# Ternary copies, first-tile slots, first-stage order and GpSimd's diagonals moved in an eight-core selective-scan kernel

## What was changed

- TensorE and ScalarE: the ternary blocks and copies get other pairs and steps, all four now keyed on the global pair or step.
- The slots of dt, delta, du and reach for the second tile are now tables of their own; the seed of the row statistics goes from step 10 to 6.
- First stage: silu 1 and tap 3 stand ahead of the absolute values of W; the exponential of A_log stands ahead of the copy of B.
- GpSimd: two diagonals, not three, ahead of drive 0, one each behind drives 0 and 1; the first gate product moves from group 8 to group 9, and three of ScalarE's sigmoid stages move with it.

```diff
@@ -53,7 +53,7 @@
 RESIDUAL_AT = (9, 13)
 ROWS_ORDER = (("b", 1), ("c", 0), ("b", 2), ("b", 3), ("c", 1), ("c", 2), ("c", 3))
 RSTD_AT = 3
-POOL_GATE_AT = (8, 12)
+POOL_GATE_AT = (9, 12)
 
 FRONT_PARTS = {"w_in0": KM * P, "taps": ET * DC, "conv_bias": ET, "ctx0": KM * (DC - 1 + BEFORE),
                "ctx1": KM * (DC - 1 + OWN), "w_in1": KM * P,
@@ -69,21 +69,23 @@
 FAR = 1e30
 
 
-ACT_SLOT = {"exponent": 6, "logarithm": 7, "own_delta": 11, "copy_duT": 14}
+ACT_SLOT = {"absolute": 6, "exponent": 6, "logarithm": 7, "own_delta": 11, "copy_duT": 14}
 DVE_SLOT = {"log_max": 7, "delta": 8, "du": 9, "reach": 9, "take_y": 14, "last_take_y": 12}
 
-ACT_FIRST = {"own_delta": 3, "seed": 10, "ternary": {2: 0, 5: 1, 10: 2, 15: 3}}
-SIGMOID_AT = {19: (0, 0), 20: (0, 1), 22: (0, 2), 24: (0, 3), 34: (1, 0), 36: (1, 1), 38: (1, 2), 40: (1, 3)}
-DVE_FIRST = {"stats": 3}
-PE_FIRST = {"ternary": {1: (1, (0, 1)), 2: (1, (2, 3)), 3: (2, (0, 1)), 4: (2, (2, 3)), 5: (3, (0, 1)),
-                        6: (3, (2, 3))}}
+ACT_FIRST = {"absolute": 7, "exponent": 7, "logarithm": 8, "own_delta": 14, "copy_duT": 15}
+OWN_DELTA_FIRST, SEED_FIRST = 3, 6
+TERNARY_AT = {4: 0, 9: 1, 12: 2, 16: 3}
+SIGMOID_AT = {19: (0, 0), 21: (0, 1), 25: (0, 2), 27: (0, 3), 34: (1, 0), 36: (1, 1), 38: (1, 2), 40: (1, 3)}
+DVE_FIRST = {"log_max": 8, "delta": 9, "du": 10, "reach": 10}
+STATS_FIRST = 3
+TERNARY_BLOCKS = {3: (1, (0, 1)), 4: (1, (2, 3)), 5: (2, (0, 1, 2, 3)), 6: (3, (0, 1)), 7: (3, (2, 3))}
 
 HALVED = 1
 TAP_ORDER = (*((e, half, k) for e in range(HALVED) for half in range(2) for k in range(1, DC)),
              (1, 0, 1), (1, 0, 2), (1, 0, 3), (2, 0, 1), (2, 0, 2), (3, 0, 1), (2, 0, 3), (3, 0, 2), (3, 0, 3))
 KEEP_WARM_AT = {NP: 3, 2 * NP: 3}
 PE_SLOT = {"project_dt": 2, "turn_du": 7}
-FIRST_PROJECT_DT = 3
+PE_FIRST = {"project_dt": 2, "turn_du": 6}
 FEED_AT = (27, 31)
 
 
@@ -398,8 +400,8 @@
             pool.tensor_scalar(neg_mean_w[:], row_sum[:], -1.0 / DI, None, ALU.mult).then_inc(s_neg_mean, 1)
             pool.wait_ge(s_b_copied, 1)
             pool.wait_ge(s_mask, 1)
-            for g in range(NG - 1):
-                diagonal(g)
+            diagonal(0)
+            diagonal(1)
             for group in range(GROUPS + WEIGHT_LAG):
                 if group == RSTD_AT:
                     gate_rstd()
@@ -407,8 +409,8 @@
                     make_gate(POOL_GATE_AT.index(group))
                 if group < GROUPS:
                     make_drive(group)
-                if group == 0:
-                    diagonal(NG - 1)
+                if group < NG - 2:
+                    diagonal(group + 2)
                 if group >= WEIGHT_LAG:
                     weight(group - WEIGHT_LAG)
                 if group in RESIDUAL_AT:
@@ -544,9 +546,9 @@
             tap(1)
             silu_u(0)
             tap(2)
-            absolute(0)
             silu_u(1)
             tap(3)
+            absolute(0)
             absolute(1)
             silu_u(2)
             absolute(2)
@@ -556,14 +558,13 @@
             act.wait_ge(s_x_proj, 1)
             act.wait_ge(s_fill, 3)
             act.activation(x_dbl[0:2 * DS + DR, :], proj[0:2 * DS + DR, :], ACT.Copy).then_inc(s_x_dbl, 1)
+            act.activation(a_pos[:], a_log, ACT.Exp).then_inc(s_a_exp, 1)
             act.wait_ge(s_b_turned, 1)
             act.activation(b_turned[:].rearrange("p c n -> p (c n)"), start[:, 0:CH * DS], ACT.Copy).then_inc(s_b_copied, 1)
             absolute_x(0)
             for piece in range(len(pieces(0))):
                 exponent(0, piece)
                 logarithm(0, piece)
-                if piece == 0:
-                    act.activation(a_pos[:], a_log, ACT.Exp).then_inc(s_a_exp, 1)
 
             copy_b0()
             copy_duT(0)
@@ -575,23 +576,24 @@
                     make_early_decay(k)
                 if k >= DECAY_LAG:
                     make_decay(k - DECAY_LAG)
+                slot = ACT_FIRST if et == 0 else ACT_SLOT
                 if et + 1 < ET:
-                    if n == ACT_SLOT["exponent"]:
+                    if n == slot["absolute"]:
                         absolute_x(et + 1)
+                    if n == slot["exponent"]:
                         exponent(et + 1, 0)
-                    if n == ACT_SLOT["logarithm"]:
+                    if n == slot["logarithm"]:
                         logarithm(et + 1, 0)
-                    if n == ACT_SLOT["own_delta"]:
+                    if n == slot["own_delta"]:
                         copy_own_delta(et + 1)
-                    if n == ACT_SLOT["copy_duT"]:
+                    if n == slot["copy_duT"]:
                         copy_duT(et + 1)
-                if et == 0:
-                    if n == ACT_FIRST["own_delta"]:
-                        copy_own_delta(0)
-                    if n == ACT_FIRST["seed"]:
-                        seed_rstd(0, ET)
-                    if n in ACT_FIRST["ternary"]:
-                        copy_ternary(ACT_FIRST["ternary"][n])
+                if k == OWN_DELTA_FIRST:
+                    copy_own_delta(0)
+                if k == SEED_FIRST:
+                    seed_rstd(0, ET)
+                if k in TERNARY_AT:
+                    copy_ternary(TERNARY_AT[k])
                 if k in SIGMOID_AT:
                     sigmoid(*SIGMOID_AT[k])
 
@@ -747,13 +749,13 @@
                 et, p = pair // NP, pair % NP
                 if pair < PAIRS:
                     make_early_drive(pair)
-                if et + 1 < ET:
-                    if p == (PE_SLOT["project_dt"] if et > 0 else FIRST_PROJECT_DT):
-                        project_dt(et + 1)
-                    if p == PE_SLOT["turn_du"]:
-                        turn_du(et + 1)
-                if et == 0 and p in PE_FIRST["ternary"]:
-                    turn_ternary(*PE_FIRST["ternary"][p])
+                slot = PE_FIRST if et == 0 else PE_SLOT
+                if et + 1 < ET and p == slot["project_dt"]:
+                    project_dt(et + 1)
+                if pair in TERNARY_BLOCKS:
+                    turn_ternary(*TERNARY_BLOCKS[pair])
+                if et + 1 < ET and p == slot["turn_du"]:
+                    turn_du(et + 1)
                 for e, at in enumerate(FEED_AT):
                     if pair == at:
                         if e == 0:
@@ -957,17 +959,18 @@
                     pair = (k - SCAN_LAG) // PN - 1
                     if pair // PG in DVE_GROUPS:
                         weight(pair)
+                slot = DVE_FIRST if et == 0 else DVE_SLOT
                 if et + 1 < ET:
-                    if n == DVE_SLOT["log_max"]:
+                    if n == slot["log_max"]:
                         log_max(et + 1)
-                    if n == DVE_SLOT["delta"]:
+                    if n == slot["delta"]:
                         round_off(et + 1)
                         make_delta(et + 1)
-                    if n == DVE_SLOT["du"]:
+                    if n == slot["du"]:
                         make_du(et + 1)
-                    if n == DVE_SLOT["reach"]:
+                    if n == slot["reach"]:
                         make_reach(et + 1)
-                if et == 0 and n == DVE_FIRST["stats"]:
+                if k == STATS_FIRST:
                     gate_stats_of(range(ET - 1, ET))
                     gate_moments(range(ET))
                 if et > 0 and k < STEPS and n == DVE_SLOT["take_y" if et < ET - 1 else "last_take_y"]:
```

## The program it belongs to

```python
xin = einsum('ed,bld->bel', in_proj_w, ctx)            # then a causal convolution of 4 taps
u = silu(conv(xin) + conv_b)
x_dbl = einsum('ke,bel->bkl', x_proj_w, u)             # dt_lo, B, C
delta = softplus(dt_proj_w @ dt_lo + dt_proj_b);  A = -exp(A_log)
state_t = state_{t-1} * exp(delta_t * A) + (delta_t * u_t) * B_t
y_t = sum_n(state_t[:, n] * C_t[n]) + D * u_t
x1 = x + swap(y * silu(layernorm(x)))                  # channels tile by tile
q = +1 / 0 / -1 of W by the threshold 0.7 * mean|W| of the row
out = x1 + layernorm(x1) @ q.T + bias
```

## Baseline

| what | value |
|---|---|
| time, median of 3 runs | 121.74 us (121.23 to 122.2) |
| the profiled execution's own time | 121.2 us |
| its span, slowest core (core 1) | 119.4 us; the eight cores 118.0 to 119.4 us |
| busy: TensorE, VectorE, ScalarE, GpSimd | 105.0, 101.4, 85.0, 91.1 us |
| mean granted TensorE clock, core 1 | 0.969 of full speed |

### Its profile

How to read it: one execution, slowest core, us unless ns; L and a number is a source line. 1 busy time by engine, 2 the same in 40 slices (tenths; PEclk the granted TensorE clock), 3 DMA queues, 4 the chain that set the end, 5 groups by cost and what they waited for, 6 DMA issues and landing times. The chain is left out here.

```text
span 119.4 us, 1625 instructions; the slowest of 8 cores (118.0 to 119.4 us)
## 1 busy us (share of the span) xinstructions
PE 105.0 (88%) x456; PEld 78.4 (66%) x456; DVE 101.4 (85%) x268; ACT 85.0 (71%) x199; POOL 91.1 (76%) x60
## 2 busy tenths in 40 slices
PE   6989969969993799999669999956999999999980
PEld 6964316759682687857458976834678788679620
DVE  2046998899939998996999999999999998999481
ACT  4025879699689688999959999994999897202110
POOL 0009897798995799999999999997999985763300
PEclk9999999999999769999967999999999999999998
DMA  3986260059784871000000000000000000000004
GB/s 47 244 254 242 90 261 0 11 172 211 162 313 178 253 174 41 5 0 0 0 0 0 3 0 0 0 3 0 3 5 0 0 0 0 3 0 0 0 0 176
DMA packets 3531, 8.51 MB, mean 71 GB/s; under 512 B 273, under 2 KB 817, under 8 KB 3522
## 3 DMA queue, kind: packets, MB, share of 16 engines
q1 hardware_dynamic: 3522, 8.41, 24.5%
HBM read 7.85 MB, written 0.56 MB: 70 GB/s over the span
## 5 line engine op out<-in xcount | busy, mean ns | idle before, releaser
L662 PE MATMUL early_drive<-diag_b,duT 128*128 128x256 f32 x128 | 35.0, 401 | 4.8 <-DVE early_decay L849 4.2
L341 POOL TENSOR_TENSOR drive<-du,b_rows 128x1024 f32<-128x1024 f32 x16 | 37.6, 2361 | 1.5 <-DVE du L831 1.4
L685 PE MATMUL y_sum<-weighted,front 128*128 128x256 f32 x128 | 32.8, 389 | 0.0
L495 ACT ACTIVATE decay<-own_delta,a_pos 128x256 f32<-128x256 f32 x64 | 29.5, 463 | 3.6 <-DVE weighted L870 3.0
L479 ACT ACTIVATE early_decay<-reach,a_pos 128x256 f32<-128x256 f32 x64 | 31.6, 496 | 0.0
L355 POOL TENSOR_TENSOR weighted<-weighted,c_rows 128x1024 f32<-128x1024 f32 (+1 forms) x13 | 28.5, 2189 | 3.1 <-DVE weighted L870 3.0
L662 PEld LDWEIGHTS early_drive<-diag_b,duT 128*128 128x128 f32 x128 | 24.3, 199 | 10.0 <-DVE early_decay L849 5.8
L849 DVE SCALAR_TENSOR_TENSOR early_decay<-early_decay,early_drive 128x256 f32<-128x256 f32 x64 | 25.7, 411 | 4.2 <-ACT early_decay L479 3.6
L870 DVE TENSOR_TENSOR_SCAN weighted<-decay,drive 128x512 f32<-128x512 f32 x24 | 29.2, 1217 | 0.0
L685 PEld LDWEIGHTS y_sum<-weighted,front 128*128 128x128 f32 x128 | 24.5, 195 | 5.7 <-issue 1.7
L799 DVE SCALAR_TENSOR_TENSOR conv<-decay,front,conv 128x511 f32<-128x511 f32 (+5 forms) x9 | 5.8, 657 | 5.9 <-ACT conv L431 5.7
(11 more groups left out here) (110 smaller groups left out, 145.3 us busy)
## 6 DMA issues: line engine op xcount, KB each, us to landing
c_rows<-bc_scratch SPq DMA_DIRECT2D x4, 512.0 KB, 15.0
b_rows<-bc_scratch SPq DMA_DIRECT2D x3, 512.0 KB, 11.5
w_ff<-in_w_ffn SPq DMA_DIRECT2D x1, 1024.0 KB, 7.7
gate<-in_rows SPq DMA_DIRECT2D x1, 1024.0 KB, 5.1
x1T<-in_xT SPq DMA_DIRECT2D x1, 512.0 KB, 19.3
out<-x1b SPq DMA_DIRECT2D x2, 256.0 KB, 2.1
front<-in_front SPq DMA_DIRECT2D x1, 450.5 KB, 7.2
front<-in_front SPq DMA_DIRECT2D x1, 397.0 KB, 4.0
```

Of the source, the lines that this page charges most:

```text
L341: pool.tensor_tensor(drive[:, group % DRIVE_RING], du[:, et % 2, BEFORE:].unsqueeze(1).broadcast_to([P, GN, OWN]), b_rows[:, g * GN:(g + 1 ...
L495: last = act.activation(decay[:, pair % DECAY_RING, half:half + OWN], own_delta[:, et % 2, :], ACT.Exp, scale=a_pos[:, et, n:n + 1])
L662: last = pe.matmul(early_drive[:, pair % 2, c * PN * P:(c + 1) * PN * P], duT[:, et % 2, c, :], diag_b[:, g, c, j:j + PN, :].rearrange("p ...
L685: last = pe.matmul(y_sum[:, 0:OWN], ident, weighted[:, group % WEIGHTED_RING, pair % PG * PN + i, :], start=False, stop=(p == NP - 1 and i ...
```

## Measured

The kernel now needs 1.6% more time.

The changed kernel takes 123.91 us (123.48 to 124.25, four runs) where the kernel before takes 121.88 us on the same chip: a ratio of 1.016, 95% interval 1.0117 to 1.0203. It is slower by some 2 us, more than twice the 0.9 us that the prediction's sum adds, and outside the stated range.

The account below looks back on a forecast made before the run. VectorE and GpSimd were taken to share the bound in the first tile and a half; VectorE's gains were given back at take_y, so 121.7 + 0.9 = 122.6 us, leaned to 122.4 us, range 120.8 to 123.3.

Parts of the forecast that it names:

- the prediction's sum: Whole kernel: 121.7 us plus 0.9 us, as VectorE leaves take_y at 67.7 instead of 66.75 us, gives 122.6 us.
- The reordered slots: VectorE, first tile and a half: new slots close most of its gaps before step 30, one of them 2.08 us.
- GpSimd was to gain nothing: GpSimd, first tile: diagonal of 1.90 us enters the busy stretch, wait of 1.76 us goes; drive 3 still starts near 41.
- The first stage: First stage: stays as it is, since silu 1 waits for the convolution, not for the absolute value ahead of it.
- The gate product was to move: GpSimd: first gate product 2 x 2.35 us later, at 66.4 for 61.72, ending about 67.7 us, when take_y can run.
- slower rival: Behind take_y: TensorE's skip waits too, early drives come late, VectorE stalls about 1 us more: 123.6 us; slower by over 1%: 0.25.
- within 1%: Whole kernel: time within 1% of the kernel before, chance 0.55.
- The way to faster: At take_y: gate product comes in time, VectorE keeps 2 us or more, kernel takes 119.7 us; faster by over 1%: 0.20.

## Review

### Why the prediction was wrong in its sum

The main cause of the outcome is one line: the first gate product of GpSimd stands one group later, behind a drive and a product by C. With it alone put back, the changed kernel took 118.67 us, 5.2 us less and 3.1 us under the kernel before. With it alone moved in the kernel before, that kernel took 123.44 us, 1.7 us more.

What held:

- The reordered slots were to close VectorE's gaps of the first tile and a half. They did: its waits between 27 and 60 us fell from 3.6 to 1.0 us, and the sum of step 30 was through at 63.80 us, three microseconds early.
- GpSimd was to gain nothing up to its drive 3, as a diagonal of 1.90 us moves into its busy stretch and a wait of 1.76 us goes. Drive 3 started at 40.55 us for 40.85 us. With the third diagonal put back in front of drive 0, the gate product came 1.92 us earlier and the kernel took 120.87 us.
- The first stage was to stay as it is. VectorE's first early sum started at 27.98 us for 27.94 us before, though GpSimd's drive 0 came 0.26 us earlier (27.84 for 28.10 us).
- The gate product was to move to 66.4 us and take_y, VectorE's product of y_sum and the gate, to 67.7 us. Traced: 66.05 and 67.41 us on the slowest core. VectorE gives back all that it had won, in a gap of 3.61 us.

The step that failed is the sum. It took the whole price to be the shift of take_y on the slowest core, 67.7 - 66.75 = 0.9 us, and put TensorE's work behind the stall at nothing. Only its slower rival priced that work, as one early drive of about 1 us that comes late. The runs showed three things in its place:

- TensorE's skip of the second tile (the product of D and u that opens the next y_sum) waits for take_y, so TensorE idled too, for 3.44 us. Behind that its granted clock was 0.51 for 6.1 us, the 1.2 GHz level: the skip took 1.22 us for 0.59 us before, the sum and the drive 1.91 us each for 1.03 us. VectorE then waited 1.45 and 0.40 us for two drives. That is 1.85 us, against 0.66 us for the shift of take_y itself. All eight cores had a second stall (0.93 to 1.45 us).
- It was the clock that made the second stall, and not the order of TensorE's list alone. With TensorE kept busy by unused products in front of the skip, VectorE's 3.6 us at take_y stayed, the sum and the drive took 1.03 us, and the second gap was gone. And with the third diagonal put back, all eight cores had the same idle time of TensorE, 2.0 us; three of them went on at half clock and had the second gap (0.78 to 0.93 us), five went on at full clock and had none. The Trainium skill, "TensorE: Matmul & The Clock Gate", Part 1, says that the throttled state is the default and that activity releases it; the trace agrees, with 0.51 behind the idle time and 1.00 where the idle time was filled.
- The 66.75 us of the slowest core were not the time of all cores. On four of the eight cores take_y had run at 65.2 to 65.6 us before, so there the shift was 1.7 to 2.2 us. The other four, the slowest among them, had run at half clock behind a TensorE gap of 2.8 us near 40 us (granted clock 0.66 to 0.71 from 40 to 45 us, against 1.00). After the change no core did so, and all eight are lined up by the gate product, at 67.2 to 67.7 us. Counted from VectorE's first early sum, take_y had come after 37.6 us on the full-clock four and after 38.7 to 38.8 us on the others. So the sum started from a core that carried 1.1 us of its own, which the change took away.

The forecast of 122.4 us, range 120.8 to 123.3, and "within 1%" as the likeliest case fell with that sum. On the slowest core of the profiles the loss was 0.66 + 1.45 + 0.40 = 2.51 us for a forecast of 0.9 us; between the medians, 121.88 and 123.91 us, it was 2.0 us. The slower rival, at 123.6 us, was 0.3 us off, and that is in part luck: it named the late skip and the second stall, but gave as the reason only that the drives come late. Where they came as late and the clock stayed up, there was no second stall. The way to faster, 119.7 us if the product came in time, is what the kernel did with the product put back, and that took 118.67 us, 1 us less than was priced.

The unused products in front of the skip won 0.55 us of time only, though the median span of the cores fell by 1.2 us over four executions of each kernel. Why some cores of that kernel still took over 121 us at full clock was not found out. So the second stall is shown to come from the clock, but how much of the kernel's time it costs is not.

### What to carry to other kernels

When work on one engine's list is moved later, look up who waits for its result and at which step that consumer will arrive after the change, not before it: here the same change made VectorE arrive 3 us earlier and its supplier 4.3 us later. Look that up on all cores, as the slowest one may carry a delay of its own that the change removes. Follow the wait through to the engines behind the waiting one. Price the first work of TensorE behind a gap like the one here (3.4 to 3.9 us) at the half clock, as all eight cores had it; behind gaps of 1.9 to 2.8 us either level came, so price both. Where a change has several independent parts, price each by itself: here one number hid a gain of 3.1 us.

### What the runs showed of the hardware

- TensorE gaps of 3.44 to 3.85 us were followed by the half clock on all eight cores of the changed kernel, on core 1 by 6.1 us at a granted clock of 0.51.
- Gaps of 1.96 to 2.00 us, in one execution of the kernel with the third diagonal put back, were followed by the half clock on three cores (sum of 1.72 to 1.91 us) and by the full clock on five (1.03 us). Gaps of 2.78 to 2.79 us, in one execution of the kernel before, were followed by the half clock on four cores and by the full clock on four. Gaps of 1.85 to 1.86 us, in one execution of the changed kernel with the product at group 8, were followed by the half clock on four cores and by the full clock on four. In this range the length of the gap alone does not tell which.
- In one execution each of the kernel before and of the kernel before with the product moved, gaps of 1.51 to 1.73 us were followed by the full clock each time.
